# One VectorE instruction for the products of two layers, and the first layer's matmuls inside the groups

## The chip, the cores and the metric

The kernel runs on one core of one Trainium2 chip. The metric is the device time of the whole program in microseconds (us).

## What is computed

A batch of 1024 rows looks up 32 embeddings of 16 numbers each (32 tables). Three layers of a compressed interaction network follow, then a small tower of three dense layers. All of it is float32.

```python
e = jnp.stack([tbl_0[ids[:, 0]], ..., tbl_31[ids[:, 31]]], axis=1)   # 1024 x 32 x 16
x0 = e; xk = x0; outs = []
for W in (W0, W1, W2):                     # (32,32,64), (32,64,64), (32,64,64)
    xk = jax.nn.relu(jnp.einsum('bmd,bhd,mhk->bkd', x0, xk, W))
    outs.append(jnp.sum(xk, axis=2))
h = jnp.concatenate([jnp.concatenate(outs, axis=1), dense_ctx], axis=1)
h = jnp.maximum(h @ W_top1 + b_top1, 0.0)  # 208 -> 512
h = jnp.maximum(h @ W_top2 + b_top2, 0.0)  # 512 -> 256
y = h @ W_top3
```

So a layer needs, for each batch row and each of the 16 embedding positions, the products of every input field with every hidden unit of the layer before, weighted and summed.

## The kernel before

The work is cut into 32 **pairs** (`PAIRS`): 8 tiles of 128 batch rows (`TILES`), times 4 slices of 4 embedding positions (`PPT`). A pair has 512 columns (`COLS`). VectorE (DVE) and GpSimd (POOL) make the elementwise products, TensorE (PE) multiplies them by the weights and sums over fields and hidden units, ScalarE (ACT) applies the ReLU and copies the result, spread over 128 partitions, into PSUM as an operand of the next layer's products. GpSimd also gathers the embedding rows and sums the layers' outputs.

All engines walk through **steps** p, with `p = PPT * tile + j`. In step p the three layers work on different pairs: the first layer on pair p-2, the second on pair p-3, the third on pair p-5 (the code calls the second and third layer n = 0 and n = 1). Steps 5 to 34 hold work of both the second and the third layer. A step has four **groups** g (`GROUPS`).

- **VectorE** (`products`, L670): for each group of a step, one instruction for the second layer, then one for the third, each of 4 x 512 = 2048 elements a partition. It multiplies `xb` (the fields of the pair, loaded by DMA into one of 5 slots) by `xk[n]` (hidden units, in PSUM), and writes `z[:, n, g % 2]`. So `z` holds two groups of each layer, and the products of group g+2 overwrite what TensorE reads in group g: they wait for `z_used[n]` of that group.
- **TensorE** (`both_layers`, L801): per group, 4 x 2 matmuls of 512 columns, second and third layer in alternation, into the two 64-row halves of one PSUM bank. In the profile a float32 matmul is two records, so a group is 16 records at L808. The group begins when both layers' `z` are there (`z2_ready`, `z3_ready`), and its last matmul of each layer signals `z_used`.
- The **first layer** (`layer1`, L780, matmuls at L793) has 5 tiles of two 256-column matmuls, 4 records a tile. The last tile has 32 rows only. Its products `z1` come from GpSimd (L462), the fifth tile's squares from ScalarE. Up to step 7 all five tiles stand in front of group 2; from step 8 two stand in front of group 0, two in front of group 1 and one in front of group 2.
- **ScalarE** in step p: the ReLU of the first layer (L509, waits for the fifth tile, `l1_done`), then `spread` of the first hidden half (u = 0, L523) for the second and third layer, then of the other half (u = 1, L527), and then the ReLUs of the other two layers (L513). VectorE's groups 0 and 1 of the next step read the u = 0 half, groups 2 and 3 the u = 1 half. A half is overwritten only when the products of this step have read it.
- In step 5, and in steps 8, 12, ... 28, TensorE also turns a new tile of gathered rows (`turn`, L829); in steps 33 to 36 it does the first part of the tower (L759, L760).
- Each DMA into `xb` waits until the third layer's product has read the slot (SyncE's queue, L326).

The order of matmuls around the change is fixed in TensorE's `step`:

```python
if p < 2 * PPT:
    if g == 2:
        layer1(p - 2, j % 2)
elif g < GROUPS - 1 and in_range(p - 2):
    layer1(p - 2, j % 2, range(2 * g, min(2 * g + 2, L1_TILES)))
```

Of the kernel before, what the change touches and what calls it, by code (L numbers as in the profile page):

```python
# [41 lines left out]
P128 = 128  # L42
# [58 lines left out]
def build_program(nc, dense_t, ids, ids_picked, packs, tables, w0_fwd, w0_bwd, w1_cin, w2_cin,  # L101
                  w_top1, b_top1, w_top2, b_top2, w_top3, y_out):
    ctx = ExitStack()
    with ctx:
# [74 lines left out]
        xk = [pb(f"xk{n}", [P128, 2, COLS]) for n in (2, 3)]  # L179
# [48 lines left out]
        z_ready = [sem("z2_ready"), sem("z3_ready")]  # L228
        z_used = [sem("z2_used"), sem("z3_used")]
# [19 lines left out]
        def tower1_parts(p):  # L249


            return TOWER1_IN_STEP.get(p, {}) if isinstance(p, int) else {}

# [41 lines left out]
        def _(sp):  # L295
# [22 lines left out]
            def load_xb(t, part):  # L318

                s = t % SLOTS  # L320
                v0, loaded, product = ((0, low_loaded[s], GROUPS - 1), (GROUP, top_loaded[s], GROUPS))[part]
                if t >= SLOTS:
                    sp.wait_ge(z_ready[1], GROUPS * (t - SLOTS) + product)
# [155 lines left out]
        def _(act):  # L479
# [36 lines left out]
            def spread(n, t, jj, u):  # L516


                act.wait_ge(r_ready[n], t + 1)
                wait(act, z_ready[n], GROUPS * (t - 1) + GROUPS // 2 * (u + 1))  # L520
                if u == 0:
                    for q in (0, 2):
                        last = nc.scalar.activation(xk[n][QUAD * q:QUAD * (q + 2), 0, :], r[n][:, jj, :], ACT.Copy)  # L523
                else:
                    for q in range(4):
                        k0 = QUAD * ((q + 1) % 2)
                        last = nc.scalar.activation(xk[n][QUAD * q:QUAD * (q + 1), 1, :], r[n][k0:k0 + QUAD, jj, :],  # L527
                                                    ACT.Copy)
                last.then_inc(xk_ready[n], 1)

            def tower1_relu(half, m):

                if m == 0:
                    act.wait_ge(tower_loaded, 16 * 7)

                    act.wait_ge(z_ready[1], GROUPS * (H1_PAIR + 1))
# [6 lines left out]
            def step(tile, j):  # L543
# [52 lines left out]
            relu(1, 0, 0, z_used[0], GROUPS, acc[1], True)  # L596
# [17 lines left out]
        def _(dve):  # L614
# [55 lines left out]
            def products(n, t, g):  # L670

                u, v0 = g // 2, GROUP * (g % 2)
# [22 lines left out]
            def step(tile, j):  # L695
                for g in range(GROUPS):
                    for n, lag in ((0, 3), (1, 5)):
                        t = PPT * tile + j - lag
                        if in_range(t):
                            products(n, t, g)  # L700
                    if PPT * tile + j == PPT and g == 1:
# [21 lines left out]
            for g in range(GROUPS):  # L723
                products(0, 0, g)
# [9 lines left out]
        def _(pe):  # L734
            pe.wait_ge(ident_ready, 1)

            def tower1(half, m):
# [75 lines left out]
            def one_layer(n, t, bank, g):  # L813

                pe.wait_ge(z_ready[n], GROUPS * t + g + 1)
                for v in range(GROUP):
                    k = GROUP * g + v
                    for c in range(2):
                        last = nc.tensor.matmul(acc[bank][HID * c:HID * (c + 1), 0:CHUNK], weights[n][:, k, :],  # L819
                                                z[:, n, g % 2, v, CHUNK * c:CHUNK * (c + 1)],  # L820
                                                start=k == 0, stop=k == 2 * MT - 1)
                last.then_inc(z_used[n], 1)
# [9 lines left out]
            def step(tile, j):  # L832
# [7 lines left out]
                for g in range(GROUPS):  # L840

                    if p < 2 * PPT:

                        if g == 2:
                            layer1(p - 2, j % 2)
                    elif g < GROUPS - 1 and in_range(p - 2):
                        layer1(p - 2, j % 2, range(2 * g, min(2 * g + 2, L1_TILES)))
                    if turn_in(p) and g == (1 if p == PPT + 1 else 2):
                        turn(turn_in(p))
                    if in_range(p - 3) and in_range(p - 5):  # L850
                        both_layers(p, j % 2, g)
                    elif in_range(p - 3):
                        one_layer(0, p - 3, j % 2, g)
                    elif in_range(p - 5):
                        one_layer(1, p - 5, j % 2, g)
# [124 lines left out]
```

## Time and profile before

| | |
|---|---|
| median of 3 runs | 645.42 us (645.41 to 646.85) |
| the profiled execution, its own time | 646.36 us |
| its span, first to last instruction | 644.5 us |
| mean granted TensorE clock | 0.995 |
| PE busy | 599.4 us (93% of the span) |
| DVE busy | 588.0 us (91%) |
| POOL busy | 439.9 us (68%) |
| ACT busy | 330.0 us (51%) |
| chain that ended last: DVE, PE, issue | 57%, 14%, 10% |

Busy time is the time with at least one instruction of the engine in flight. The ends of matmuls are modelled, so a busy PE need not be at its peak. The 1.9 us between the profiled execution's time and its span lie around the program's instructions.

### The profile page before, as it was taken

What the parts mean: (1) busy time and instruction counts of PE and PEld (TensorE: products, weight loads), DVE (VectorE), ACT (ScalarE), POOL (GpSimd) and SP (SyncE); (2) the same over time, 40 slices, a digit from 0 to 9 for tenths busy, and PEclk for the clock granted to TensorE, in tenths of its full rate; (3) what the DMA queues carried; (4) which work ended last, traced back from release to release, by engine and by line L of the source; (5) the groups of instructions that cost most, each with busy time, mean ns of one, the idle gap of its engine ahead of it and who ended that gap; (6) DMA issues with size and microseconds to landing.
All of it is one profiled execution on the core that took longest, in us unless ns stands there. A gap on an engine that the chain in (4) does not pass through costs nothing.

```text
span 644.5 us, 8575 instructions
## 1 busy us (share of the span) xinstructions
PE 599.4 (93%) x3110; PEld 257.8 (40%) x3110; DVE 588.0 (91%) x289; ACT 330.0 (51%) x579; POOL 439.9 (68%) x354
## 2 busy tenths in 40 slices
PE   7878988899999899999999999999999999999998
PEld 6745333333333343343333333433333333333443
DVE  5579999799999999999999999999999999999820
ACT  0326544566655454566665555555566665552512
POOL 6778878888888878888888888867880834020310
PEclk9989999899999999999999999999999999999999
DMA  8687594247443744366443833384445643000000
GB/s 301 159 288 265 106 341 140 93 113 278 142 141 82 237 120 122 131 203 192 152 135 89 287 110 130 96 232 136 152 132 162 225 144 134 1 1 1 2 1 0
DMA packets 49197, 93.05 MB, mean 144 GB/s; under 512 B 12881, under 2 KB 35873, under 8 KB 40834
## 3 DMA queue, kind: packets, MB, share of 16 engines
q1 hardware_dynamic: 39554, 89.60, 41.9%
q0 software_dynamic: 7584, 1.96, 3.2%
q10 hardware_dynamic: 2016, 0.93, 0.6%
q8 instruction: 25, 0.41, 0.3%
q14 instruction: 18, 0.15, 0.1%
HBM read 82.75 MB, written 9.70 MB: 143 GB/s over the span
## 4 chain that ended last, share of the span: by engine, by line
DVE 57%; PE 14%; issue 10%; POOL 9%; DMA 5%; SPq 3%; ACT 1%; ACTq 1%; DVEq 0%; POOLq 0%
DVE z L680 55%; PE acc_l L808 6%; POOL rows L407 4%; POOL z L462 4%; DMA wheel<-lines 2%; DMA x<-wheel 2%; PE acc_l L819 1%; PE acc_l L793 1%; DMA xb<-pack 1%; PE xk L771 1%; SPq L333 1%; SPq L289 1%; DVE rows L654 1%; POOL zacc L422 1%; ACTq L289 1%
## 5 line engine op out<-in xcount | busy, mean ns | idle before, releaser
L680 DVE TENSOR_TENSOR z<-xb,xk 128x2048 f32<-128x2048 f32 x256 | 564.1, 2277 | 19.0 <-PE acc_l L808 9.9
L808 PE MATMUL acc_l<-z,w_sb 128*64 128x512 f32 x1920 | 438.7, 598 | 24.6 <-DVE z L680 24.5
L407 POOL DMA_INDIRECT rows<-tbl,ids_sb x224 | 215.4, 962 | 68.5 <-issue 67.3
L808 PEld LDWEIGHTS acc_l<-z,w_sb 128*64 128x64 f32 x1920 | 149.8, 137 | 268.8 <-issue 267.8
L462 POOL TENSOR_TENSOR z<-x,xb 128x2048 f32<-128x2048 f32 x29 | 132.4, 4566 | 44.8 <-DMA xb<-wheel 44.4
L527 ACT ACTIVATE xk<-r 32x512 f32<-32x512 f32 x256 | 151.6, 592 | 15.3 <-DVE z L680 11.5
L509 ACT ACTIVATE r<-acc_l 64x256 f32<-64x256 f32 x72 | 27.2, 378 | 185.5 <-PE acc_l L793 182.1
L793 PE MATMUL acc_l<-z,w_sb 128*64 128x256 f32 (+1 forms) x640 | 87.9, 386 | 7.7 <-POOL z L462 4.8
L523 ACT ACTIVATE xk<-r 64x512 f32<-64x512 f32 x128 | 76.2, 596 | 6.1 <-DVE z L680 3.6
L793 PEld LDWEIGHTS acc_l<-z,w_sb 128*64 128x64 f32 (+1 forms) x640 | 49.0, 136 | 68.5 <-issue 58.5
L422 POOL TENSOR_TENSOR zacc<-zacc,r 128x512 f32<-128x512 f32 (+1 forms) x32 | 40.8, 1275 | 45.9 <-ACT r L513 31.0
L513 ACT ACTIVATE r<-acc_l 64x512 f32<-64x512 f32 x60 | 35.5, 591 | 2.1 <-PE acc_l L808 0.6
L819 PE MATMUL acc_l<-z,w_sb 128*64 128x256 f32 x256 | 32.1, 400 | 4.5 <-DVE z L680 4.5
L422 POOL TENSOR_TENSOR zacc<-r 128x512 f32<-128x512 f32 (+1 forms) x16 | 20.4, 1273 | 15.7 <-ACT r L513 15.7
L819 PEld LDWEIGHTS acc_l<-z,w_sb 128*64 128x64 f32 x256 | 19.0, 142 | 18.0 <-DVE z L680 6.0
L500 ACT ACTIVATE z<-x 32x512 f32<-32x512 f32 x32 | 20.1, 629 | 10.8 <-DMA x<-wheel 8.7
L730 DVE COPY xb<-xk 1x512 f32<-1x512 f32 x1 | 0.7, 681 | 25.3 <-PE xk L914 25.3
L493 ACT ACTIVATE lines<-turned 128x512 f32<-128x512 f32 x8 | 4.8, 598 | 36.4 <-PE turned L829 36.4
L484 ACT ACTIVATE rows_t<-rows 128x512 f32<-128x512 f32 x8 | 5.0, 624 | 33.1 <-DVE rows L654 19.9
L778 PE MATMUL acc_l<-ident 128*128 128x128 f32 x132 | 17.4, 296 | 1.7 <-POOL ident L439 1.7
L778 PEld LDWEIGHTS acc_l<-ident 128*128 128x128 f32 x132 | 16.8, 210 | 2.6 <-POOL ident L439 1.7
L444 POOL DMA_INDIRECT rows<-tbl,ids_sb x13 | 13.2, 1013 | 4.9 <-issue 3.7
(60 smaller groups left out, 126.1 us busy)
## 6 DMA issues: line engine op xcount, KB each, us to landing
xb<-wheel SPq DMA_DIRECT2D x64, 1024.0 KB, 5.7
x<-wheel SPq DMA_DIRECT2D x124, 64.0 KB
rows<-tbl,ids_sb POOLq DMA_INDIRECT x237
wheel<-lines SPq DMA_DIRECT2D x12, 160.0 KB
wheel<-lines SPq DMA_DIRECT2D x7, 256.0 KB
wheel<-lines SPq DMA_DIRECT2D x7, 192.0 KB
wheel<-lines SPq DMA_DIRECT2D x6, 224.0 KB
xb<-pack SPq DMA_DIRECT2D x1, 1152.0 KB, 10.0
```

The costliest lines, as they stand in the source:

```text
L407: pool.indirect_dma_start(out=rows[:, tile % 2, n, :], out_offset=None, in_=tables[n], in_offset=bass.IndirectOffsetOnAxis(ap=ids_sb[:, n: ...
L422: pool.tensor_tensor(zacc[n][:, :], first, out[:, jj, :], ALU.add).then_inc(summed[n], 1)
L462: pool.tensor_tensor(z1[:, slot, 0:L1_FULL, :], x4[:, slot, :].unsqueeze(1).broadcast_to([P128, L1_FULL, COLS]), xb[:, s, 0:L1_FULL, :], A ...
L509: last = nc.scalar.activation(r[n][:, jj, CHUNK * c:CHUNK * (c + 1)], sums[HID * c:HID * (c + 1), 0:CHUNK], ACT.Relu)
L513: last = nc.scalar.activation(r[n][:, jj, :], sums[side:side + HID, :], ACT.Relu)
L523: last = nc.scalar.activation(xk[n][QUAD * q:QUAD * (q + 2), 0, :], r[n][:, jj, :], ACT.Copy)
L527: last = nc.scalar.activation(xk[n][QUAD * q:QUAD * (q + 1), 1, :], r[n][k0:k0 + QUAD, jj, :], ACT.Copy)
L680: nc.vector.tensor_tensor(z[:, n, g % 2, :, :], xb[:, s, v0:v0 + GROUP, :], xk[n][:, u, :].unsqueeze(1).broadcast_to([P128, GROUP, COLS]), ...
L778: nc.tensor.matmul(bank[:, 0:P128], ident[:, :], ident[:, :], start=True, stop=True)
L793: last = nc.tensor.matmul(acc1[HID * c:HID * (c + 1), 0:CHUNK], w0_sb[0:rows_k, k, :], z1[0:rows_k, slot, k, CHUNK * c:CHUNK * (c + 1)], s ...
L808: last = nc.tensor.matmul(acc[bank][HID * n:HID * (n + 1), :], weights[n][:, k, :], z[:, n, g % 2, v, :], start=k == 0, stop=k == 2 * MT - 1)
L819: last = nc.tensor.matmul(acc[bank][HID * c:HID * (c + 1), 0:CHUNK], weights[n][:, k, :], z[:, n, g % 2, v, CHUNK * c:CHUNK * (c + 1)], st ...
```

## The change

One VectorE instruction now makes the products of both layers for a group: `products_of_both`, 2 x 2048 elements a partition. For that the four PSUM operands become one tensor `xk_both` with the hidden half in front of the layer, so that both layers' half lies side by side. `xb` is read with a stride from one pair's slot to the other's. Where the second layer's slot has the higher number, the two layers change sides in `z` and `xk` (`side_of`), so that the stride is positive. Steps with one layer alone keep an instruction of 2048 elements (`products_alone`).

The semaphores of the two layers become one: `z_ready` and `z_used` count groups (`made`). TensorE signals `z_used` once a group, at its last matmul. The first layer's tiles move from in front of a group to between its matmuls (`l1_between`): in steps 5 to 7 into group 2 (one before each of v = 0, 1, 2 and two before v = 3), from step 8 before v = 0 and v = 2 of groups 0 and 1, and before v = 0 of group 2. The wait for `z_ready` stands ahead of the first of them.

```diff
+        xk_both = pb("xk", [P128, 2, 2, COLS])
+        xk = [xk_both[:, u, :, :] for u in range(2)]
-        z_ready = [sem("z2_ready"), sem("z3_ready")]
-        z_used = [sem("z2_used"), sem("z3_used")]
+        z_ready = sem("z_ready")
+        z_used = sem("z_used")
+        def made(p, g=0):
+            return GROUPS * (p - 3) + g
+        def side_of(n, p):
+            if in_range(p - 3) and in_range(p - 5):
+                later = (p - 3) % SLOTS > (p - 5) % SLOTS
+                return 1 - n if later else n
+            return n
+        def l1_between(p, g):
+            if not in_range(p - 2):
+                return {}
+            if p < 2 * PPT:
+                return {0: [0], 1: [1], 2: [2], 3: [3, 4]} if g == 2 else {}
+            return {0: {0: [0], 2: [1]}, 1: {0: [2], 2: [3]}, 2: {0: [4]}}.get(g, {})
...
                 act.wait_ge(r_ready[n], t + 1)
-                wait(act, z_ready[n], GROUPS * (t - 1) + GROUPS // 2 * (u + 1))
+                p = t + 3 + 2 * n
+                wait(act, z_ready, made(p - 1, GROUPS // 2 * (u + 1)))
...
+            def products_of_both(p, g):
+                u, v0 = g // 2, GROUP * (g % 2)
+                (s2, loads), (s3, _) = load_of(p - 3), load_of(p - 5)
+                if u == 0:
+                    dve.wait_ge((top_loaded if v0 else low_loaded)[s2], loads)
+                if g % 2 == 0:
+                    for n in range(2):
+                        dve.wait_ge(xk_ready[n], 2 * (p - 3 - 2 * n) + u + 1)
+                src = xb[:, min(s2, s3), v0:v0 + GROUP, :]
+                src = bass.AP(src.tensor, src.offset,
+                              [list(src.ap[0]), [abs(s2 - s3) * MT * COLS, 2], [COLS, GROUP], [1, COLS]])
+                wait(dve, z_used, made(p, g) - 1)
+                nc.vector.tensor_tensor(z[:, :, g % 2, :, :], src,
+                                        xk[u].unsqueeze(2).broadcast_to([P128, 2, GROUP, COLS]),
+                                        ALU.mult).then_inc(z_ready, 1)
...
-            def both_layers(p, bank, g):
-                pe.wait_ge(z_ready[0], GROUPS * (p - 3) + g + 1)
-                pe.wait_ge(z_ready[1], GROUPS * (p - 5) + g + 1)
+            def both_layers(p, bank, g, first_layer):
+                pe.wait_ge(z_ready, made(p, g) + 1)
                 for v in range(GROUP):
                     k = GROUP * g + v
+                    if v in first_layer:
+                        layer1(p - 2, p % 2, first_layer[v])
                     for n in range(2):
                         last = nc.tensor.matmul(acc[bank][HID * n:HID * (n + 1), :], weights[n][:, k, :],
-                                                z[:, n, g % 2, v, :], start=k == 0, stop=k == 2 * MT - 1)
-                        if v == GROUP - 1:
-                            last.then_inc(z_used[n], 1)
+                                                z[:, side_of(n, p), g % 2, v, :], start=k == 0, stop=k == 2 * MT - 1)
+                last.then_inc(z_used, 1)
```

On VectorE, before, in the first half of step 6 (`z2` and `xk2` belong to the second layer, `z3` and `xk3` to the third):

```order
L680 TENSOR_TENSOR z<-xb,xk 128x2048 [waits z2_used,xk2_ready,xb_low_loaded3]
L680 TENSOR_TENSOR z<-xb,xk 128x2048 [waits z3_used,xk3_ready]
L680 TENSOR_TENSOR z<-xb,xk 128x2048 [waits z2_used,xb_top_loaded3]
L680 TENSOR_TENSOR z<-xb,xk 128x2048 [waits z3_used]
L680 TENSOR_TENSOR z<-xb,xk 128x2048 [waits z2_used,xk2_ready]
```

On VectorE, with the change, the whole of step 6:

```order
L720 TENSOR_TENSOR z<-xb,xk 128x2x2048 [waits xk3_ready,z_used,xk2_ready,xb_low_loaded3]
L720 TENSOR_TENSOR z<-xb,xk 128x2x2048 [waits z_used,xb_top_loaded3]
L720 TENSOR_TENSOR z<-xb,xk 128x2x2048 [waits z_used,xk3_ready,xk2_ready]
L720 TENSOR_TENSOR z<-xb,xk 128x2x2048 [waits z_used]
```

Eight instructions became four, and the first of a step now waits for the operands of both layers.

On TensorE, before, groups 1 and 2 of step 6 (L793 writes the first layer's sums, L808 the other two's):

```order
L808 MATMUL acc_l_0<-z,w_sb 64x512 [waits z3_ready,z2_ready]
L808 MATMUL acc_l_0<-z,w_sb 64x512 x7
L793 MATMUL acc_l<-z,w_sb 64x256 [waits r1_ready,z1_ready]
L793 MATMUL acc_l<-z,w_sb 64x256 x7
L793 MATMUL acc_l<-z,w_sb 64x256 [waits squares_ready]
L793 MATMUL acc_l<-z,w_sb 64x256
L808 MATMUL acc_l_0<-z,w_sb 64x512 [waits z3_ready,z2_ready]
L808 MATMUL acc_l_0<-z,w_sb 64x512 x7
```

On TensorE, with the change, group 2 of step 6 (L836 is the first layer, L852 the other two):

```order
L836 MATMUL acc_l<-z,w_sb 64x256 [waits r1_ready,z1_ready,z_ready]
L836 MATMUL acc_l<-z,w_sb 64x256
L852 MATMUL acc_l_0<-z,w_sb 64x512 x2
L836 MATMUL acc_l<-z,w_sb 64x256 x2
L852 MATMUL acc_l_0<-z,w_sb 64x512 x2
L836 MATMUL acc_l<-z,w_sb 64x256 x2
L852 MATMUL acc_l_0<-z,w_sb 64x512 x2
L836 MATMUL acc_l<-z,w_sb 64x256 x2
L836 MATMUL acc_l<-z,w_sb 64x256 [waits squares_ready]
L836 MATMUL acc_l<-z,w_sb 64x256
L852 MATMUL acc_l_0<-z,w_sb 64x512 x2
```

The first layer's ten matmuls moved behind the wait for this group's products, and its fifth tile moved almost to the group's end.

On TensorE, before, the first three groups of step 9:

```order
L793 MATMUL acc_l<-z,w_sb 64x256 [waits z1_ready,r1_ready,r3_ready,r2_ready]
L793 MATMUL acc_l<-z,w_sb 64x256 x3
L808 MATMUL acc_l_1<-z,w_sb 64x512 [waits z3_ready,z2_ready]
L808 MATMUL acc_l_1<-z,w_sb 64x512 x7
L793 MATMUL acc_l<-z,w_sb 64x256 x4
L808 MATMUL acc_l_1<-z,w_sb 64x512 [waits z3_ready,z2_ready]
L808 MATMUL acc_l_1<-z,w_sb 64x512 x7
L793 MATMUL acc_l<-z,w_sb 64x256 [waits squares_ready]
L793 MATMUL acc_l<-z,w_sb 64x256
L808 MATMUL acc_l_1<-z,w_sb 64x512 [waits z3_ready,z2_ready]
```

On TensorE, with the change, the same three groups:

```order
L836 MATMUL acc_l<-z,w_sb 64x256 [waits z1_ready,z_ready,r1_ready,r3_ready,r2_ready]
L836 MATMUL acc_l<-z,w_sb 64x256
L852 MATMUL acc_l_1<-z,w_sb 64x512 x4
L836 MATMUL acc_l<-z,w_sb 64x256 x2
L852 MATMUL acc_l_1<-z,w_sb 64x512 x4
L836 MATMUL acc_l<-z,w_sb 64x256 [waits z_ready]
L836 MATMUL acc_l<-z,w_sb 64x256
L852 MATMUL acc_l_1<-z,w_sb 64x512 x4
L836 MATMUL acc_l<-z,w_sb 64x256 x2
L852 MATMUL acc_l_1<-z,w_sb 64x512 x4
L836 MATMUL acc_l<-z,w_sb 64x256 [waits squares_ready,z_ready]
L836 MATMUL acc_l<-z,w_sb 64x256
```

Every tile of the first layer moved from the time ahead of a group's wait to the time behind it.

## Rows read from the trace of the kernel before

**Rows 1.** The page: busy time, share of the span and instructions of each engine.

```profile
PE 599.4 (93%) x3110; PEld 257.8 (40%) x3110; DVE 588.0 (91%) x289; ACT 330.0 (51%) x579; POOL 439.9 (68%) x354
```

**Rows 2.** Timeline of DVE, 60 to 640 us: start, length, instructions merged, idle before.

```profile
59.27 17.67 DVE L680 TENSOR_TENSOR z<-xb,xk 128x2048 f32<-128x2048 f32 x8 [0.33 <-ACT xk L523]
77.97 17.67 DVE L680 TENSOR_TENSOR z<-xb,xk 128x2048 f32<-128x2048 f32 x8 [1.03 <-PE acc_l L808]
...
115.37 8.88 DVE L680 TENSOR_TENSOR z<-xb,xk 128x2048 f32<-128x2048 f32 x4 [1.03 <-PE acc_l L808]
127.21 8.88 DVE L680 TENSOR_TENSOR z<-xb,xk 128x2048 f32<-128x2048 f32 x4 [2.97 <-PE acc_l L808]
136.32 79.21 DVE L680 TENSOR_TENSOR z<-xb,xk 128x2048 f32<-128x2048 f32 x36 [0.23 <-PE acc_l L808]
216.66 35.25 DVE L680 TENSOR_TENSOR z<-xb,xk 128x2048 f32<-128x2048 f32 x16 [1.13 <-PE acc_l L808]
252.28 334.17 DVE L680 TENSOR_TENSOR z<-xb,xk 128x2048 f32<-128x2048 f32 x152 [0.37 <-PE acc_l L808]
```

**Rows 3.** Timeline of DVE, 300 to 340 us.

```profile
298.45 41.84 DVE L680 TENSOR_TENSOR z<-xb,xk 128x2048 f32<-128x2048 f32 x19
```

**Rows 4.** Timeline of PE, 300 to 319 us.

```profile
300.87 3.65 PE L808 MATMUL acc_l<-z,w_sb 128*64 128x512 f32 x16
304.33 1.06 PE L793 MATMUL acc_l<-z,w_sb 128*64 128x256 f32 x8
...
308.85 0.65 PE L793 MATMUL acc_l<-z,w_sb 32*64 32x256 f32 x4
309.66 3.65 PE L808 MATMUL acc_l<-z,w_sb 128*64 128x512 f32 x16 [0.16 <-DVE z L680]
```

**Rows 5.** Timeline of ACT, 309 to 318 us.

```profile
309.55 0.77 ACT L509 ACTIVATE r<-acc_l 64x256 f32<-64x256 f32 x2 [7.61 <-PE acc_l L793]
310.35 2.43 ACT L523 ACTIVATE xk<-r 64x512 f32<-64x512 f32 x4
```

**Rows 6.** Instructions of DVE by line and shape: busy us, mean ns of one.

```profile
L680 DVE TENSOR_TENSOR z<-xb,xk 128x2048 f32<-128x2048 f32 x256 | 564.1, 2277 | 19.0 <-PE acc_l L808 9.9 <-DMA xb<-wheel 6.9 <-PE acc_l L819 1.5
...
L719 DVE TENSOR_TENSOR z<-x,xk 128x1024 f32<-128x1024 f32 x2 | 2.4, 1218 | 1.4 <-PE xk L888 1.4
```

**Rows 7.** Timeline of PE, 240 to 262 us.

```profile
248.58 3.63 PE L808 MATMUL acc_l<-z,w_sb 128*64 128x512 f32 x16
...
252.01 1.06 PE L793 MATMUL acc_l<-z,w_sb 128*64 128x256 f32 x8
...
252.88 3.63 PE L808 MATMUL acc_l<-z,w_sb 128*64 128x512 f32 x16
...
256.44 0.65 PE L793 MATMUL acc_l<-z,w_sb 32*64 32x256 f32 x4
...
257.02 3.65 PE L808 MATMUL acc_l<-z,w_sb 128*64 128x512 f32 x16
```

**Rows 8.** Timeline of PE and ACT, 56 to 100 us.

```profile
57.98 2.43 ACT L523 ACTIVATE xk<-r 64x512 f32<-64x512 f32 x4
...
60.43 4.83 ACT L527 ACTIVATE xk<-r 32x512 f32<-32x512 f32 x8
...
71.75 2.50 PE L793 MATMUL acc_l<-z,w_sb 128*64 128x256 f32 x20
...
82.60 3.65 PE L808 MATMUL acc_l<-z,w_sb 128*64 128x512 f32 x16 [1.33 <-DVE z L680]
```

**Rows 9.** Timeline of PE, 117 to 128 us.

```profile
120.93 1.55 PE L793 MATMUL acc_l<-z,w_sb 128*64 128x256 f32 x8 [2.26 <-POOL z L462]
```

**Rows 10.** Timeline of PE, 20 to 60 us.

```profile
35.84 5.36 PE L819 MATMUL acc_l<-z,w_sb 128*64 128x256 f32 x32 [2.39 <-DVE z L680]
43.04 2.52 PE L793 MATMUL acc_l<-z,w_sb 128*64 128x256 f32 x20 [1.84 <-DVE z L691]
```

**Rows 11.** Busy time by engine in one stretch; PEclk, the granted clock, third from last.

```profile
120.93:127.00 6.07, 6.07 (x26) 2.78 (x28) 3.32 (x2) 0.72 (x2) 5.30 (x6) 0.72 0.02 1
```

More of the change, by code:

```diff
@@ L322, in load_xb @@
                 if t >= SLOTS:
-                    sp.wait_ge(z_ready[1], GROUPS * (t - SLOTS) + product)
+                    sp.wait_ge(z_ready, made(t - SLOTS + 5, product))
                 src = wheel[t // PPT % 2, t % PPT, SHIFT[v0]:, :]
@@ L519, in spread @@
                 act.wait_ge(r_ready[n], t + 1)
-                wait(act, z_ready[n], GROUPS * (t - 1) + GROUPS // 2 * (u + 1))
+                p = t + 3 + 2 * n
+                wait(act, z_ready, made(p - 1, GROUPS // 2 * (u + 1)))
+                into = xk[u][:, side_of(n, p), :]
                 if u == 0:
                     for q in (0, 2):
-                        last = nc.scalar.activation(xk[n][QUAD * q:QUAD * (q + 2), 0, :], r[n][:, jj, :], ACT.Copy)
+                        last = nc.scalar.activation(into[QUAD * q:QUAD * (q + 2), :], r[n][:, jj, :], ACT.Copy)
                 else:
@@ L526, in spread @@
                         k0 = QUAD * ((q + 1) % 2)
-                        last = nc.scalar.activation(xk[n][QUAD * q:QUAD * (q + 1), 1, :], r[n][k0:k0 + QUAD, jj, :],
+                        last = nc.scalar.activation(into[QUAD * q:QUAD * (q + 1), :], r[n][k0:k0 + QUAD, jj, :],
                                                     ACT.Copy)
@@ L668, in _, with products_alone @@
                 .then_inc(w0_ready, 1)
-            def products(n, t, g):
-                u, v0 = g // 2, GROUP * (g % 2)
+            def products_alone(n, p, g):
+                t, u, v0 = p - 3 - 2 * n, g // 2, GROUP * (g % 2)
                 s, loads = load_of(t)
@@ L695, in step @@
             def step(tile, j):
+                p = PPT * tile + j
                 for g in range(GROUPS):
[L697 to L701, printed above, removed]
+                    if in_range(p - 3) and in_range(p - 5):
+                        products_of_both(p, g)
+                    elif in_range(p - 3):
+                        products_alone(0, p, g)
+                    elif in_range(p - 5):
+                        products_alone(1, p, g)
+                    if p == PPT and g == 1:
                         first_products(2, 0)
@@ L723, in _ @@
             for g in range(GROUPS):
-                products(0, 0, g)
+                products_alone(0, 3, g)
                 if g == 1:
@@ L819, in one_layer @@
                         last = nc.tensor.matmul(acc[bank][HID * c:HID * (c + 1), 0:CHUNK], weights[n][:, k, :],
[L820 removed]
+                                                z[:, side_of(n, p), g % 2, v, CHUNK * c:CHUNK * (c + 1)],
                                                 start=k == 0, stop=k == 2 * MT - 1)
[L822 removed]
+                last.then_inc(z_used, 1)
             def turn(tile):
@@ L840, in step @@
                 for g in range(GROUPS):
[L842 to L847, printed above, removed]
+                    alone_here = not (in_range(p - 3) and in_range(p - 5))
+                    if alone_here and g == 2 and in_range(p - 2):
+                        layer1(p - 2, j % 2)
                     if turn_in(p) and g == (1 if p == PPT + 1 else 2):
```

33 lines of the change are left out of this document (16 added, 17 removed).

## The prediction

> **What bounds the kernel now.** I read the page's busy shares first: TensorE 93%, VectorE 91% [rows 1]. Two engines that full may take turns in waiting for each other, so I looked at which one waits. VectorE's timeline shows hardly a gap: 36 instructions in one piece from 136.32, 152 in one from 252.28, with stalls of 1.03 us ahead of steps 6, 7 and 8 and some single ones up to 2.97 [rows 2]. From the piece of 19 [rows 3] the distance from start to start is (41.84 - 2.28) / 18 = 2.198 us, though one instruction lasts 2.277 [rows 6]: successive ones overlap by 0.08. A step of eight is 17.58 us.
>
> TensorE follows. A second-layer and a third-layer product begin at 298.45 - 2.198 and 298.45; the latter ends at 300.73, and the group's matmuls begin at 300.87 [rows 3, 4], 0.14 later. At 309.66 the row itself names VectorE as releaser. So VectorE is the bound in the steady steps, TensorE is almost as full, and ahead of groups 0 and 1 the first layer's two tiles just fit into the time in which TensorE would wait: 304.33 + 0.87 is 305.20, and the products are there for 305.27.
>
> What matters for this change is how much slack VectorE has when it comes back to a half of `z`. I call T the end of the last product of group g. TensorE starts at T + 0.14 and its 16 records take 3.65. In the place where VectorE really waited, the records ended at 248.58 + 3.63 = 252.21 and the product began at 252.28 [rows 2, 7]: 0.07. The half is free at T + 3.86; VectorE wants it at T - 0.08 + 2 x 2.198 = T + 4.32. The slack is 0.46 us, with the first layer's tiles in front of the group, where they are done before T.
>
> **The joined instruction.** From 1024 to 2048 elements the time grows from 1218 to 2277 ns [rows 6], 1.059 a thousand. So 4096 elements take D = 2.277 + 2 x 1.059 = 4.395 us, with starts 4.32 apart if the overlap of 0.08 stays: 0.08 saved a group, 9.6 us in the 30 steps x 4 groups, if nothing else changed. No row shows the four-dimensional pattern. Bounds for D: 4 x 1.059 = 4.24 (no fixed part) and 2.198 + 2.277 = 4.475 (nothing saved). I take 4.395, since the three rows lie on one line.
>
> The Trainium skill ("VectorE: DVE Perf Modes", section on the TRN2 errata) gives (N + 151) / 0.96 ns for a float32 product of two tensors, and says that the fixed part is exposed between instructions and paid once by one large tile. By it, as an estimate, a joined pair spares 0.157 us, 120 pairs 18.9, and the kernel would come to 626.5. The trace agrees with the duration (2277 against 2291 ns) but not with the exposure: starts stand 2.198 apart.
>
> **The steady steps, 9 to 33.** Now the first layer's tiles stand behind the wait. Two tiles take 0.87 (252.01 to 252.88, no wait between [rows 7]), so group 0 or 1 releases its half at T + 0.14 + 0.87 + 3.65 + 0.07 = T + 4.73. VectorE's instruction for g+1 started at T - 0.08, and the next could start at T - 0.08 + 4.32 = T + 4.24. It waits 0.49 us ahead of group 2. Group 1's release comes as late, but VectorE has already been moved by 0.49, so group 3 does not wait again. Group 2 holds the 32-row tile, which takes 0.58 (256.44 to 257.02 [rows 7]): release at T + 4.44, a wait of 0.20 ahead of the next group 0. Group 3 has no tile and no wait. Queued behind each of these waits are only VectorE's own later products, and TensorE waits for those. The step becomes a loop, 2 D + 4.73 + 4.44 = 17.96 us against 17.58: +0.38, and **25 steps give +9.5**. With D at its bounds the step is 17.65 or 18.12, +1.8 or +13.5 in all.
>
> **Steps 5, 6 and 7.** All five tiles now stand inside group 2, the fifth just ahead of the last two matmuls. A pair of matmuls takes 3.43 / 4 = 0.86 (248.58 to 252.01), a tile 0.43, the change to the 32-row tile 0.13 (252.88 + 3.43 to 256.44), that tile to its end 0.65 [rows 7]. The first layer is done at T + 0.14 + 3 x (0.43 + 0.86) + 0.43 + 0.13 + 0.65 = T + 5.22 (T ends group 2's products). ScalarE then needs 3.28 us from the tile's end (308.85 + 0.65) to the end of the four copies (310.35 + 2.43) [rows 4, 5], and VectorE starts 0.08 later, as at 59.27 after the copies that end at 59.19 [rows 2, 8]. The next step begins at T + 8.58 where VectorE is free at T + 4.24: a stall of 4.34, a step of 4 x 4.32 + 4.34 = 21.62. Now these steps take 18.70 (59.27 to 77.97, and 115.37 is three of them on [rows 2]). **+2.9 each, +8.8.** From step 8 the same chain ends at T + 0.14 + 0.65 + 3.36 = T + 4.15, just in time.
>
> The first joined product also waits for the third layer's copies: the four end at 60.41, the two it waited for at 59.19 [rows 8]. **+1.2.**
>
> **The clock after those stalls.** In such a step TensorE ends group 3 about 9.5 us after T and gets its next products at T + 8.58 + 4.40 + 0.14 = 13.1: idle 3.6 us. Before, an idle time of 1.33 [rows 8] or 1.84 [rows 10] left the matmuls at speed, but after 2.26 [rows 9] and 2.39 [rows 10] they ran long, and in the 6.07 us from 120.93 the granted clock was 0.72 [rows 11], a mixture of the levels 1.2 and 2.4 GHz: 0.28 x 6.07 = 1.7 us lost. If group 0 of steps 6, 7 and 8 loses that, its half is free at T + 5.56 in steps 6 and 7 (a wait of 1.32) and 1.7 later than above in step 8: **+4.3**, or nothing.
>
> **What goes away.** Step 8 takes 20.95 now (115.37 to 136.32), since TensorE waited for GpSimd's first-layer products, done by 120.9 [rows 2, 9]. With the change TensorE asks for them past 130, and the step takes 17.96: **-3.0**. The stalls at 216.66 and 252.28 (1.13 and 0.37) should go too, as VectorE is over 10 us later by then: **-1.5**, or nothing if GpSimd is later as well. Step 34 without a first layer (-0.3) and the turns in front of group 2 (about 0.1 in five steps) leave +0.2.
>
> **Sum.** 9.5 + 8.8 + 1.2 + 4.3 - 3.0 - 1.5 + 0.2 = +19.5. The profiled execution of 646.36 becomes 665.9; it stands 0.9 above the median, so the median of 645.42 becomes **665**.
>
> **Rivals.**
> - *Faster: the first layer's tiles hide inside the group.* They write another bank than the group, and if two of them lengthened it by under 0.38 us (0.87 now) no half would come late, and VectorE would stay the bound with 17.28 a step: 25 x -0.30 = -7.5, step 8 -3.7. In steps 5 to 7 the fifth tile would still end late, at T + 3.79, a stall of 2.91, +4.5. With 1.2 + 4.3 - 1.5 - 0.3 that is -3.0, 642.4. About 0.5 us for two tiles is where it tips. For it: nothing waits between them. Against it: the rows around 252 show matmuls and tiles each at its full length, one after the other. Without the early steps' cost, the 9.6 saved on VectorE would be all: 635.8. The Trainium skill's rule above belongs here, with 626.5. Chance for these together 8%.
> - *The clock holds.* Only two idle times here were followed by slow matmuls. Then 661; 12%.
> - *The joined instruction saves nothing* (D = 4.475): steady steps +13.5, 669; 13%.
> - *No change*: the waits come out so short that they cancel the saving; it needs D near 4.24 and early copies that end 2 us sooner. 4%.
>
> The forecast has 60%, and 3% is left for stalls of GpSimd or DMA that no row shows. The range reaches from 652 (D = 4.24 and the clock holds) to 674 (D = 4.475, the -1.5 not regained, 1.7 more of clock, 2 for more changes of tile shape). The likeliest case's own range is 658 to 671. Faster and slower mean by over 0.3%, 1.9 us, about what can be told from no change. Slower: 60 + 12 + 13 + 3 = 88%.
>
> **What would show it.** VectorE's joined instruction at 4.40 us; starts 4.32 apart from group 0 to 1 and 2 to 3, a wait for TensorE of 0.49 ahead of group 2 and 0.20 ahead of group 0; steps of 17.96. Steps 5 to 7 near 21.6 with ScalarE's copies (L545 in the changed kernel) as releaser, then matmuls at a lower granted clock. No wait of TensorE for GpSimd in step 8. I am wrong if VectorE's joined products run without gaps, or if groups with two tiles take no longer than those with none.

## The result and the profile after

The changed kernel takes 674.09 us (median of four, 672.63 to 675.44) against 646.02 for the one before beside it: a ratio of 1.0434, 95% interval 1.0418 to 1.045. Forecast were 665 and a range up to 674. The direction and the places were as forecast; the loss of 28 us was half as large again as the 19.5 of the sum.

The profiled execution took 672.63 (span 670.8), 26.3 above the one before, which is what the rows below add up to. Line numbers after the change are other ones: L720 is the joined product (L680), L702 the product of one layer, L836 the first layer's matmul (L793), L852 that of the other two layers (L808), L529 and L545 ScalarE's ReLU of the first layer and its copies for u = 0 (L509, L523).

The page after, busy time, share and instructions of each engine, answers to [rows 1]. Neither engine has more to do: TensorE's 3110 records are the same (its busy time grew by 3.5 us), and VectorE is busy for 3.0 us less. TensorE's share fell from 93 to 90%, VectorE's from 91 to 87%.

```profile
PE 602.9 (90%) x3110; PEld 249.4 (37%) x3110; DVE 585.0 (87%) x169; ACT 330.4 (49%) x579; POOL 440.2 (66%) x354
```

The page's chain that ended last, by engine: VectorE had 57% of it before.

```profile
PE 54%; DVE 31%; issue 7%; DMA 3%; POOL 2%; ACT 1%; SPq 1%; ACTq 0%; DVEq 0%
```

VectorE's timeline after, which answers to [rows 2, 3]. The columns are the start, the length of the merged piece, how many instructions it holds, and the idle time before it with its releaser.

```profile
60.70 17.41 DVE L720 TENSOR_TENSOR z<-xb,xk 128x4096 f32<-128x4096 f32 x4 [1.66 <-ACT xk L545]
82.81 8.75 DVE L720 TENSOR_TENSOR z<-xb,xk 128x4096 f32<-128x4096 f32 x2 [4.70 <-ACT xk L545]
93.95 8.75 DVE L720 TENSOR_TENSOR z<-xb,xk 128x4096 f32<-128x4096 f32 x2 [2.38 <-PE acc_l L852]
107.00 8.75 DVE L720 TENSOR_TENSOR z<-xb,xk 128x4096 f32<-128x4096 f32 x2 [4.30 <-ACT xk L545]
117.99 8.75 DVE L720 TENSOR_TENSOR z<-xb,xk 128x4096 f32<-128x4096 f32 x2 [2.24 <-PE acc_l L852]
131.04 8.75 DVE L720 TENSOR_TENSOR z<-xb,xk 128x4096 f32<-128x4096 f32 x2 [4.30 <-ACT xk L545]
140.33 8.75 DVE L720 TENSOR_TENSOR z<-xb,xk 128x4096 f32<-128x4096 f32 x2 [0.54 <-PE acc_l L852]
149.38 8.75 DVE L720 TENSOR_TENSOR z<-xb,xk 128x4096 f32<-128x4096 f32 x2 [0.30 <-PE acc_l L852]
...
304.21 17.61 DVE L720 TENSOR_TENSOR z<-xb,xk 128x4096 f32<-128x4096 f32 x4 [0.54 <-PE acc_l L852]
322.35 17.61 DVE L720 TENSOR_TENSOR z<-xb,xk 128x4096 f32<-128x4096 f32 x4 [0.53 <-PE acc_l L852]
```

Two instructions last 8.75 and one 4.416 (median of the 120), so they start 4.334 apart. From step 9 on a piece begins with group 2, after a wait for TensorE; in the step after a turn, and once elsewhere, one begins with group 0 too (149.38). From 304.21 to 322.35 a step is 18.14 us, where it was 17.58. Steps 5, 6 and 7 begin at 60.70, 82.81 and 107.00 and take 22.11, 24.19 and 24.04 (18.70 before); the next step's first product waits 4.70 or 4.30 for ScalarE's copies.

The loop of the steady step is seen on TensorE (after, answers to [rows 4]; `issue` stands where the profile shows no releaser):

```profile
308.69 0.65 PE L836 MATMUL acc_l<-z,w_sb 32*64 32x256 f32 x4 [0.32 <-DVE z L720]
...
317.70 0.65 PE L836 MATMUL acc_l<-z,w_sb 128*64 128x256 f32 x4 [1.03 <-issue]
318.15 1.92 PE L852 MATMUL acc_l<-z,w_sb 128*64 128x512 f32 x8
319.87 0.63 PE L836 MATMUL acc_l<-z,w_sb 128*64 128x256 f32 x4
320.30 1.92 PE L852 MATMUL acc_l<-z,w_sb 128*64 128x512 f32 x8
322.02 0.63 PE L836 MATMUL acc_l<-z,w_sb 128*64 128x256 f32 x4
```

The product of group 0, alone in VectorE's timeline of these microseconds, is this one:

```profile
313.07 4.42 DVE L720 TENSOR_TENSOR z<-xb,xk 128x4096 f32<-128x4096 f32 x1
```

It ends at T = 317.49. TensorE begins with a tile at 317.70 and ends the group at 320.30 + 1.92 = 322.22; VectorE's group 2 begins at 322.35. So the half is free at T + 0.21 + 4.52 + 0.13 = T + 4.86. After group 2 (T = 304.21 + 4.42 = 308.63) the next group 0 begins at 313.07, T + 4.44. VectorE would have been ready at 308.55 + 4.33 = 312.88 (group 3 began at 308.63 - 0.08), so this second wait is 0.19.

### The profile page after: what moved, and what is told of

It reads as the page before. It is cut to its first block, busy times and chain, and to the rows that moved or that the text cites. A ratio compares the mean times of both kernels' runs of the same rounds, so it can differ in the third digit from the quotient of the medians.

```text
span 670.8 us, 8335 instructions
## 1 busy us (share of the span) xinstructions
PE 602.9 (90%) x3110; PEld 249.4 (37%) x3110; DVE 585.0 (87%) x169; ACT 330.4 (49%) x579; POOL 440.2 (66%) x354
## 4 chain that ended last, share of the span: by engine, by line
PE 54%; DVE 31%; issue 7%; DMA 3%; POOL 2%; ACT 1%; SPq 1%; ACTq 0%; DVEq 0%
PE acc_l L852 40%; DVE z L720 29%; PE acc_l L836 7%; DMA wheel<-lines 2%; POOL rows L464 2%; PE acc_l L862 1%; PE xk L814 1%; DVE z L702 1%; ACT xk L545 1%; DMA x<-wheel 1%; PE turned L872 1%; PE acc_l L802 1%; DMA rows<-tbl,ids_sb 1%; PE acc_l L803 1%; PE turned L814 1%
## 5 line engine op out<-in xcount | busy, mean ns | idle before, releaser
L720 DVE TENSOR_TENSOR z<-xb,xk 128x4096 f32<-128x4096 f32 x120 | 525.1, 4418 | 38.2 <-PE acc_l L852 21.3
L852 PE MATMUL acc_l<-z,w_sb 128*64 128x512 f32 x1920 | 452.7, 602 | 11.4 <-DVE z L720 9.3
L852 PEld LDWEIGHTS acc_l<-z,w_sb 128*64 128x64 f32 x1920 | 146.3, 138 | 231.4 <-issue 192.6
L836 PE MATMUL acc_l<-z,w_sb 128*64 128x256 f32 (+1 forms) x640 | 99.8, 387 | 44.1 <-issue 30.9
L529 ACT ACTIVATE r<-acc_l 64x256 f32<-64x256 f32 x72 | 27.3, 379 | 208.6 <-PE acc_l L836 205.2
L836 PEld LDWEIGHTS acc_l<-z,w_sb 128*64 128x64 f32 (+1 forms) x640 | 44.5, 135 | 138.4 <-issue 89.0
L545 ACT ACTIVATE xk<-r 64x512 f32<-64x512 f32 x128 | 76.2, 596 | 5.8 <-DVE z L720 2.1
L702 DVE TENSOR_TENSOR z<-xb,xk 128x2048 f32<-128x2048 f32 x16 | 35.9, 2284 | 9.8 <-DMA xb<-wheel 6.5
L862 PE MATMUL acc_l<-z,w_sb 128*64 128x256 f32 x256 | 30.6, 384 | 4.9 <-DVE z L702 4.9
L862 PEld LDWEIGHTS acc_l<-z,w_sb 128*64 128x64 f32 x256 | 17.4, 136 | 18.6 <-DVE z L702 7.1
```

The lines of the kernel that those rows point to most:

```text
L545: last = nc.scalar.activation(into[QUAD * q:QUAD * (q + 2), :], r[n][:, jj, :], ACT.Copy)
L702: nc.vector.tensor_tensor(z[:, side_of(n, p), g % 2, :, :], xb[:, s, v0:v0 + GROUP, :], xk[u][:, side_of(n, p), :].unsqueeze(1).broadcast_ ...
L720: nc.vector.tensor_tensor(z[:, :, g % 2, :, :], src, xk[u].unsqueeze(2).broadcast_to([P128, 2, GROUP, COLS]), ALU.mult).then_inc(z_ready, 1)
L836: last = nc.tensor.matmul(acc1[HID * c:HID * (c + 1), 0:CHUNK], w0_sb[0:rows_k, k, :], z1[0:rows_k, slot, k, CHUNK * c:CHUNK * (c + 1)], s ...
```

## The experiments

Each kernel ran beside the kernel before on the same chip. The ratios are those of the mean times to that one, with their 95% intervals; the times given are medians. The median of the kernel before was 644.91 us beside the first four kernels below, 645.62 beside the one kept busy in steps 6 to 8 and the one without the join and with fewer gathers, and 645.29 beside the others.

**All tiles in front again, the join kept.**

```diff
-                    alone_here = not (in_range(p - 3) and in_range(p - 5))
-                    if alone_here and g == 2 and in_range(p - 2):
-                        layer1(p - 2, j % 2)
+                    if p < 2 * PPT:
+                        if g == 2:
+                            layer1(p - 2, j % 2)
+                    elif g < GROUPS - 1 and in_range(p - 2):
+                        layer1(p - 2, j % 2, range(2 * g, min(2 * g + 2, L1_TILES)))
...
-                        both_layers(p, j % 2, g, l1_between(p, g))
+                        both_layers(p, j % 2, g, {})
```

> The joined instruction stays; all tiles of the first layer stand in front of their groups again, as in the kernel before. Theory of the place: the whole loss comes from the tiles behind the wait. Then there is no wait of VectorE for TensorE ahead of group 2, a steady step is 4 x 4.33 = 17.34 us (17.58 before), steps 5 to 7 take about 18.5, and the kernel comes to about 641 (638 to 644), the gain held down by TensorE's waits for GpSimd around steps 8, 13 and 15. Theory of the join: the coarser hand-over and the single semaphore cost the time; then it stays above 660.

Measured: 643.69 us, ratio 0.9971 (0.9955 to 0.9988). All of the loss is gone, and a little more. VectorE's timeline of this kernel:

```profile
217.81 60.73 DVE L720 TENSOR_TENSOR z<-xb,xk 128x4096 f32<-128x4096 f32 x14 [3.19 <-PE acc_l L852]
278.69 69.39 DVE L720 TENSOR_TENSOR z<-xb,xk 128x4096 f32<-128x4096 f32 x16 [0.16 <-ACT xk L545]
348.25 69.39 DVE L720 TENSOR_TENSOR z<-xb,xk 128x4096 f32<-128x4096 f32 x16 [0.17 <-ACT xk L545]
```

Sixteen instructions, four steps, stand in one piece; a step is (348.25 - 278.69) / 4 = 17.39 us. With the tiles in front the join does no harm. The wait of 3.19 in step 13 is more than before (1.13 [rows 2]) and keeps the kernel near the upper end of what was expected. It begins with a wait of TensorE for GpSimd's product, and the group behind it took 5.30 us, 1.65 more than the 3.65 of others:

```profile
211.46 1.19 PE L836 MATMUL acc_l<-z,w_sb 128*64 128x256 f32 x8 [2.04 <-POOL z L482]
212.37 5.30 PE L852 MATMUL acc_l<-z,w_sb 128*64 128x512 f32 x16
```

**The tiles inside the groups, the products not joined**: the kernel before with `l1_between` and the loop of `both_layers` that calls it, and both pairs of semaphores.

```diff
-            def both_layers(p, bank, g):
+            def both_layers(p, bank, g, first_layer):
...
                     k = GROUP * g + v
+                    if v in first_layer:
+                        layer1(p - 2, p % 2, first_layer[v])
                     for n in range(2):
...
-                        both_layers(p, j % 2, g)
+                        both_layers(p, j % 2, g, l1_between(p, g))
```

> The kernel before with two VectorE instructions a group and two pairs of semaphores; only the first layer's tiles move between the matmuls. Theory of the place: a half of z comes free at T + 4.8 where VectorE wants it at T + 4.32, so a steady step is about 18.1 us, steps 5 to 7 about 21 to 24, and the kernel comes to about 666 (660 to 672). Theory of the join: no change, 646.

Measured: 670.09 us, ratio 1.0388 (1.0353 to 1.0424). VectorE's timeline of this kernel:

```profile
79.99 17.67 DVE L688 TENSOR_TENSOR z<-xb,xk 128x2048 f32<-128x2048 f32 x8 [2.95 <-ACT xk L531]
...
167.60 17.83 DVE L688 TENSOR_TENSOR z<-xb,xk 128x2048 f32<-128x2048 f32 x8 [0.56 <-PE acc_l L818]
185.98 17.83 DVE L688 TENSOR_TENSOR z<-xb,xk 128x2048 f32<-128x2048 f32 x8 [0.56 <-PE acc_l L818]
```

Without the join a steady step has the same wait ahead of group 2 (0.56) and takes 18.38, 0.3 more than expected. The place of the tiles alone makes most of the loss, 25.2 of the 28.1 us; the rival that puts the loss on the coarser hand-over falls.

The join has a share in the early steps. Here the first product of a step waits for two of ScalarE's copies, and the wait is 2.95; in the changed kernel it waits for four, and the wait is 4.30 to 4.70. TensorE idles 2.33 ahead of group 0 of step 6, not 4.00, and the group runs at speed:

```profile
84.63 3.65 PE L818 MATMUL acc_l<-z,w_sb 128*64 128x512 f32 x16 [2.33 <-DVE z L688]
```

Steps 5 to 7 take 61.9 us in this kernel and 70.3 in the changed one. In the steady steps the join gives back 0.24 each (18.38 against 18.14), some 6 us.

**Inside the groups from step 8 only, and in steps 5 to 7 only.** Each is the changed kernel with one part of the old order put back.

```diff
+                    if p < 2 * PPT:
+                        if g == 2:
+                            layer1(p - 2, j % 2)
...
-                        both_layers(p, j % 2, g, l1_between(p, g))
+                        both_layers(p, j % 2, g, l1_between(p, g) if p >= 2 * PPT else {})
```

> The changed kernel, but in steps 5 to 7 the five tiles stand in front of group 2 again. Theory of the place: these steps fall from 22.1, 24.2 and 24.0 to about 18.5, no matmul runs at the low clock there, TensorE just about meets GpSimd's product in step 8, and the steady steps stay at 18.14: about 659.5 (657 to 663). If the first joined product or the clock elsewhere were the cause, it stays above 668.

```diff
+                    if p >= 2 * PPT and g < GROUPS - 1 and in_range(p - 2):
+                        layer1(p - 2, j % 2, range(2 * g, min(2 * g + 2, L1_TILES)))
...
-                        both_layers(p, j % 2, g, l1_between(p, g))
+                        both_layers(p, j % 2, g, l1_between(p, g) if p < 2 * PPT else {})
```

> The changed kernel, but from step 8 on the tiles stand in front of their groups again; steps 5 to 7 stay as changed (22.1, 24.2, 24.0). Theory of the place: a steady step is 17.34, 0.8 us less in each of 25 steps: about 653 (650 to 656). If the loop through TensorE is not what holds the steady steps, they stay at 18.1 and the kernel at 673.

Measured: 662.36 us, ratio 1.0252 (1.0217 to 1.0286), and 651.68, ratio 1.0089 (1.0059 to 1.0119). VectorE's timeline of the first:

```profile
79.87 17.41 DVE L720 TENSOR_TENSOR z<-xb,xk 128x4096 f32<-128x4096 f32 x4 [1.48 <-PE acc_l L852]
98.37 17.42 DVE L720 TENSOR_TENSOR z<-xb,xk 128x4096 f32<-128x4096 f32 x4 [1.08 <-PE acc_l L852]
...
312.88 17.61 DVE L720 TENSOR_TENSOR z<-xb,xk 128x4096 f32<-128x4096 f32 x4 [0.54 <-PE acc_l L852]
331.02 17.61 DVE L720 TENSOR_TENSOR z<-xb,xk 128x4096 f32<-128x4096 f32 x4 [0.54 <-PE acc_l L852]
```

And of the second:

```profile
83.95 8.75 DVE L720 TENSOR_TENSOR z<-xb,xk 128x4096 f32<-128x4096 f32 x2 [4.70 <-ACT xk L545]
...
218.50 69.39 DVE L720 TENSOR_TENSOR z<-xb,xk 128x4096 f32<-128x4096 f32 x16 [0.16 <-ACT xk L545]
288.05 69.39 DVE L720 TENSOR_TENSOR z<-xb,xk 128x4096 f32<-128x4096 f32 x16 [0.16 <-ACT xk L545]
```

Each half of the move keeps its own loss: an early step falls to 98.37 - 79.87 = 18.50 with the late ones at 18.14, or a late one to 17.39 with 4.70 still there. Over the kernel with all tiles in front, the late steps' order costs about 18.7 us and the early steps' about 8.0, 26.7 in all, and together they cost 30.4. By the profiles three things keep the two from adding up. The stall of 3.19 (and one of 0.68 in step 11) goes in each of the two kernels, but can go only once: 4.1 us. Step 7 lost time to the clock only where both orders were changed: 2.3. Against that, step 8 took 3.6 longer in the first of the two kernels, where TensorE waited for ScalarE and for the rows that GpSimd gathers (it was expected just to meet GpSimd's product there), and not with both.

**One tile in front and one inside, in groups 0 and 1.**

```diff
+                    if p < 2 * PPT:
+                        if g == 2:
+                            layer1(p - 2, j % 2)
+                    elif g < GROUPS - 1 and in_range(p - 2):
+                        layer1(p - 2, j % 2, [2 * g])
...
-                        both_layers(p, j % 2, g, l1_between(p, g))
+                        both_layers(p, j % 2, g, {0: [2 * g + 1]} if p >= 2 * PPT and g < 2 and in_range(p - 2) else {})
```

> The joined instruction, steps 5 to 7 with the tiles in front of group 2; from step 8 one tile in front of groups 0, 1 and 2 each and only one tile inside groups 0 and 1. Theory of the loop: the half comes free at T + 0.14 + 0.43 + 3.65 + 0.13 = T + 4.35 against T + 4.25 wanted, so a wait of 0.1 us a step, 17.44 instead of 17.34 with none inside and 18.14 with all inside: about 646 (645 to 648). If tiles inside a group cost by their number and not by a threshold, the step lies half way, at 17.75, and the kernel at 652.

Measured: 645.89 us, ratio 1.0013 (0.9997 to 1.0029). VectorE's timeline:

```profile
350.05 69.78 DVE L720 TENSOR_TENSOR z<-xb,xk 128x4096 f32<-128x4096 f32 x16 [0.54 <-ACT xk L545]
420.37 69.58 DVE L720 TENSOR_TENSOR z<-xb,xk 128x4096 f32<-128x4096 f32 x16 [0.55 <-ACT xk L545]
```

Four steps take 70.32 us, 17.58 each, 0.19 more than with no tile inside and 0.56 less than with all of them. The sixteen products last 69.78 where they took 69.39, which is 0.10 a step, what the loop gave (0.05 in the next piece). The rest is the wait for ScalarE in the step after a turn, 0.54 where it was 0.16. So the tiles cost by the threshold, not by their number, which would be 0.37 a step.

**TensorE kept busy through the early stalls.** The line that repeats 10 small matmuls in step 5 also does so in steps 6 and 7, and in a second kernel in 6, 7 and 8.

```diff
-                if p == PPT + 1:
+                if p in (PPT + 1, PPT + 2, PPT + 3):
                     keep_warm(WARM_BOTH, acc[j % 2])
```

> The changed kernel with 10 small matmuls more at the start of steps 6 and 7, whose result is not used, so that TensorE idles about 1.5 us there instead of 4.0 and 3.6. Theory of the clock: the waits of 2.38 and 2.24 us ahead of group 2 of these steps came from matmuls at the lower granted clock; they fall to about 0.54, the two steps from 24.2 and 24.0 to about 22.4, and the kernel by 3.4 to about 670.5. If something else made these groups long, the waits stay over 2 us and the kernel at 674.

> The changed kernel with 10 unused small matmuls at the start of steps 6, 7 and 8. Theory of the clock: the group 0 of step 8 was slow in some executions only (a wait of 0.54 in one profile, 2.10 and 3.08 in two of its variants); with it warm as well the kernel is at about 667.5, the scatter of 2.8 us between executions shrinks to about 1, and the three waits ahead of group 2 are 0.2 to 0.6. If the scatter has another source, it stays near 3 us.

Measured: 669.37 us, ratio 1.0385 (1.0351 to 1.042), and 668.34 (668.00 to 669.31), ratio 1.0354 (1.033 to 1.0379). The first one's timeline of VectorE:

```profile
83.04 17.42 DVE L720 TENSOR_TENSOR z<-xb,xk 128x4096 f32<-128x4096 f32 x4 [4.70 <-ACT xk L545]
104.76 17.41 DVE L720 TENSOR_TENSOR z<-xb,xk 128x4096 f32<-128x4096 f32 x4 [4.30 <-ACT xk L545]
126.47 8.75 DVE L720 TENSOR_TENSOR z<-xb,xk 128x4096 f32<-128x4096 f32 x2 [4.30 <-ACT xk L545]
137.33 8.75 DVE L720 TENSOR_TENSOR z<-xb,xk 128x4096 f32<-128x4096 f32 x2 [2.10 <-PE acc_l L852]
```

The waits ahead of group 2 of steps 6 and 7 (2.38 and 2.24) are gone, the steps take 21.72 and 21.71. In this execution step 8 had such a wait, of 2.10, where the changed kernel's profile had 0.54. With step 8 kept busy too it is 0.39, and four executions lie within 1.3 us where the changed kernel's lay within 2.8. By the ratios, 1.0434 and 1.0354, the clock cost the changed kernel about 5.2 us. The expected 667.5 came out 0.8 higher, which I leave open.

**The order of TensorE's waits.** From step 8 on, ahead of group 0, `both_layers` waits for `z1_ready` and `r_ready[0]` before `z_ready`, not after it.

```diff
-            def layer1(t, slot, tiles=range(L1_TILES)):
-                if tiles[0] == 0:
+            def layer1(t, slot, tiles=range(L1_TILES), waited=False):
+                if tiles[0] == 0 and not waited:
...
+                waited = p >= 2 * PPT and first_layer.get(0, [1])[0] == 0
+                if waited:
+                    pe.wait_ge(z1_ready, p - 1)
+                    wait(pe, r_ready[0], p - 2)
                 pe.wait_ge(z_ready, made(p, g) + 1)
...
-                        layer1(p - 2, p % 2, first_layer[v])
+                        layer1(p - 2, p % 2, first_layer[v], waited)
```

> The changed kernel, but ahead of group 0 from step 8 on TensorE waits for the first layer's products and ReLU before it waits for the group's products, not after. If the 0.21 us from the end of VectorE's product to TensorE's start (0.14 in the kernel before) is the time of working through waits that stand behind the last one to be fulfilled, it falls to about 0.14 and a steady step from 18.14 to 18.07: 672 in all, within the scatter, so the profile's step decides. If it is not, the step stays at 18.14.

Measured: 672.18 us, ratio 1.04 (1.0374 to 1.0427). VectorE's timeline:

```profile
180.91 17.61 DVE L720 TENSOR_TENSOR z<-xb,xk 128x4096 f32<-128x4096 f32 x4 [0.47 <-PE acc_l L856]
198.99 17.60 DVE L720 TENSOR_TENSOR z<-xb,xk 128x4096 f32<-128x4096 f32 x4 [0.47 <-PE acc_l L856]
```

The step is 18.08, 0.06 less, and the wait 0.47 in place of 0.54, as expected. The medians alone couldn't have told it. The hand-over itself is seen in step 18, on VectorE and on TensorE:

```profile
316.69 4.42 DVE L720 TENSOR_TENSOR z<-xb,xk 128x4096 f32<-128x4096 f32 x1
321.25 0.65 PE L836 MATMUL acc_l<-z,w_sb 128*64 128x256 f32 x4 [0.96 <-DVE z L720]
```

The product ends at 321.11, and TensorE begins 0.14 later, not 0.21.

**GpSimd relieved in steps 8 to 11, with the join and without it.** Both have all tiles in front.

```diff
-GATHERS = {DVE_PAIRS: TPC + 4} | {t: TPC + 1 for t in range(2 * PPT - 1, 3 * PPT - 1)}
+GATHERS = {DVE_PAIRS: TPC + 4}
```

> The joined instruction with all tiles in front, and GpSimd gathers 8 rows a step instead of 9 in steps 8 to 11 (the rest later). With the tiles in front VectorE waited 3.19 us in step 13, behind TensorE, which waited for GpSimd's first-layer product. If GpSimd's load in these steps is what holds the joined kernel back, 4 x 1.25 = 5 us less of it there removes that wait: about 640.5 (639 to 642). If the product is late because of its transfers, it stays at 643.7.

> The kernel before, with two VectorE instructions a group and the tiles in front, and GpSimd gathers 8 rows a step instead of 9 in steps 8 to 11. It tells the join from the gathers. If the join saves 0.06 us a group once nothing comes late, this kernel loses only its stalls of 1.13 and 0.37 us in steps 13 and 15 and keeps steps of 17.58: about 644 (643 to 645), 4 above the joined one with fewer gathers. If the gathers made the whole gain there, it comes to 640 as well.

Measured: 639.86 us, ratio 0.9923 (0.9894 to 0.9951), with the join; 643.27, ratio 0.9962 (0.9949 to 0.9976), without. The joined one is faster than the kernel before, and than the other by its median; the two intervals just touch. Its timeline of VectorE runs from step 9 to the middle of step 34 without a wait for TensorE:

```profile
136.97 69.39 DVE L720 TENSOR_TENSOR z<-xb,xk 128x4096 f32<-128x4096 f32 x16 [1.82 <-ACT xk L545]
206.53 69.39 DVE L720 TENSOR_TENSOR z<-xb,xk 128x4096 f32<-128x4096 f32 x16 [0.16 <-ACT xk L545]
```

The wait of 3.19 is gone, so GpSimd's load in these steps was what held the joined kernel back. Between the two lie 3.4 us by the medians and 2.5 by the ratios, which the join is worth once nothing comes late; 25 steps x (17.58 - 17.39) are 4.8, and the joined one's first product pays 1.4 of it back.

## Why the prediction fell short

The mechanism was right: the loop through TensorE, the late copies, the clock after them. What failed is the size of the steady step, whose two hand-overs were taken at 0.14 and 0.07 us and measured 0.21 and 0.13. By the prediction's own terms, measured in the two profiled executions from the starts of steps 5, 8, 9 and 34:

| term | forecast | measured |
|---|---|---|
| first joined product waits for both layers' copies | +1.2 | +1.4 |
| steps 5 to 7, with the clock in 6 and 7 | +8.8 + 2.6 | +14.2 |
| step 8, with its share of the clock | -3.0 + 1.7 | -2.6 |
| steps 9 to 33, with turns and old stalls gone | +9.5 + 0.5 - 1.5 | +13.7 |
| from step 34 on | -0.3 | -0.4 |
| sum | +19.5 | +26.3 |

**The joined instruction.** 4.395 was forecast and 4.416 came, starts 4.334 apart instead of 4.32: 0.06 saved a group, not 0.08. The four-dimensional pattern costs nothing of its own. The Trainium skill ("VectorE: DVE Perf Modes", section on the TRN2 errata) gives (N + 151) / 0.96 ns for a float32 add of two tensors, 4424 for 4096 elements as an estimate; for the product here the trace agrees within 0.2%. As for what a join spares, the starts decide, and they say 0.06.

**The steady step is the term that failed in size.** It was to add 0.38, 9.5 us in 25 steps, and added 0.56, 14.0 us. The loop VectorE, TensorE, VectorE holds it, and two tiles cost 0.87 as read from [rows 7] (4.52 with the group, to the digit). But the hand-overs at its two ends were read too short: 0.14 came to 0.21 and 0.07 to 0.13. The former is shown by an experiment: waits that stand behind the decisive one cost 0.07, and go when they are put ahead of it. Before, only `z_ready` stood at a group's start, the others ahead of the tiles. The Trainium skill ("Perfetto Trace Analysis", section on identifying dependency chains) says that an instruction which waits for several engines may have separate wait instructions put in front of it. The 0.07 is in line with that; on VectorE the chain that ended last has one of 0.05 us, at 322.26. The other 0.06, from TensorE to VectorE, no experiment isolates. In that chain this hand-over is 0.12, and 0.09 both before (at 252.28) and in the kernel with the products not joined (at 315.14), so about half of the 0.06 goes with the join. With D 0.02 longer, twice, the step is 0.18 above 17.96, which is 4.5 us in 25 steps. The rest of that row is 0.2 instead of 0.1 in each of the five steps with a turn, and a wait of 0.48 in one step.

**Steps 5 to 7.** They took 2.8 us more than forecast: 0.5 in step 5, where no clock was in play, and 1.2 and 1.1 in the next two. The first layer ended at T + 5.15 (forecast 5.22) and ScalarE's copies 3.28 later, as read. ScalarE's rows after, which answer to [rows 5] in step 5, where T is 73.78:

```profile
78.98 0.77 ACT L529 ACTIVATE r<-acc_l 64x256 f32<-64x256 f32 x2 [8.93 <-PE acc_l L836]
79.78 2.43 ACT L545 ACTIVATE xk<-r 64x512 f32<-64x512 f32 x4
```

VectorE started 0.60 after the copies' end at 82.21, and 0.20 after it in the next two steps, where 0.08 was taken from [rows 2, 8]. The 0.12 may be its further waits; why the first of them has 0.4 more is open, and it stood there with the tiles in front too (1.48 against 1.08).

**The clock** fell in steps 6 and 7, and its size was wrong too. The chain that ended last gives group 0 of step 6 as one piece (start, length):

```profile
87.38 6.44 PE acc_l L852 x16
```

6.44 us for 16 records that take 3.65 at speed, 2.8 more, so VectorE waited 2.38, not 1.32. The rows of busy time by stretch show the granted clock in the third column from the end; 0.57 lies near the lower of the levels 1.2 and 2.4 GHz:

```profile
87.38:94.00 6.62, 6.62 (x18) 2.18 (x20) 4.24 (x2) 1.52 (x3) 5.57 (x6) 0.57 0.92 325
...
135.50:142.00 6.50, 6.32 (x36) 3.13 (x38) 5.96 (x2) 2.53 (x5) 5.73 (x5) 1.00 0.01 1
```

The second row is step 8, where TensorE had been idle just as long and the clock held; so the profiled execution lacks the third loss of the forecast, by luck: that is why step 8 came out at -2.6. In all, by the experiment above, the clock cost about 5.2 us, where 4.3 was forecast. The 1.46 between this execution and the median seem to go with the clock: the two executions of 675 us have a mean granted clock of 0.985 and 0.987, the other two 0.99. That these two had step 8's loss is likely by the two experiments above, but no profile of the two executions exists to show it.

**Step 8** no longer waits for GpSimd, and the stalls in steps 13 and 15 went, as forecast. The rivals fell: two tiles lengthened their group by all of their 0.87 and hid nothing, the clock did not hold, and the joined instruction saved 0.06. The saving on VectorE alone, 635.8 in the first rival, shows only with the tiles in front and GpSimd relieved, and there in part: 639.86.

## What to carry to other kernels

Work that fits into the time an engine spends waiting for its next input must stand ahead of that wait: behind it, it lengthens the loop that hands the buffer back, and with two buffers the producer stalls as soon as the added work is longer than the slack, here 0.46 us. Before moving work, read the slack of the hand-back from the trace, release to next use, and count both hand-overs with all the waits that the moved instructions bring along. What a fused instruction spares is lost again where another engine comes late (here GpSimd: 643.69 with its load, 639.86 without), so look which engine is late next. And a fused instruction waits for the inputs of both its parts, which lengthened the stalls in steps 5 to 7.

## What the runs showed that was not expected

- An idle time of 3.60 to 4.00 us of TensorE was followed by matmuls at a granted clock near half in steps 6 and 7 of the changed kernel, but not always: after 3.67 in step 8 of its profile the clock was 1.00, while VectorE waited 2.10 at the same place in the profile of the kernel kept busy in steps 6 and 7. Other profiles show the same: the clock was 1.00 after 3.60 in step 7 of the kernel with the early steps' order only, and after 2.33 in step 6 without the join, but 0.68 after 2.04 in step 13 of the kernel with all tiles in front. So the length of the idle time alone didn't tell what followed. The row of step 8, on TensorE:

```profile
135.68 0.65 PE L836 MATMUL acc_l<-z,w_sb 128*64 128x256 f32 x4 [3.67 <-issue]
```

- The order of waits that are already satisfied was worth 0.07 us at the start of group 0 on TensorE: 18.14 and 18.08 us a step.
